# Routing inverse with pair numbers in the one-hots, a fixed first item, and a spare gather in front of each expert loop

**Profiler page.** The page is one execution under the profiler, slowest core; times in us unless marked ns, Lnnn a source line. Parts: engine busy times, 40 slices in busy tenths (PEclk is TensorE's granted clock), DMA queues, the critical chain, the costliest instruction groups (busy, mean ns, idle before and its releaser), DMA issues.

```text
span 318.1 us, 7853 instructions
## 1 busy us (share of the span) xinstructions
PE 288.5 (91%) x2041; PEld 241.5 (76%) x2041; DVE 154.0 (48%) x494; ACT 187.8 (59%) x704; POOL 189.2 (59%) x245
## 2 busy tenths in 40 slices
PE   8794899999999985999999999588799999999984
PEld 5732799999999854566677766343799999999853
DVE  0699212111121208799999999998221111121204
ACT  2863599998776502435544554292699998776300
POOL 6034777777775601865677778224777777776600
PEclk9999699999999999999999999965799999999999
DMA  6954866776774153000000000022866777774166
GB/s 179 306 178 128 246 174 194 192 192 188 204 211 131 41 138 137 1 0 2 0 1 3 0 1 33 4 101 54 252 184 184 194 193 196 202 210 121 41 185 221
DMA packets 23558, 41.53 MB, mean 131 GB/s; under 512 B 4065, under 2 KB 6113, under 8 KB 23522
## 3 DMA queue, kind: packets, MB, share of 16 engines
q1 hardware_dynamic: 19426, 32.68, 36.3%
q0 software_dynamic: 4096, 8.40, 8.6%
HBM read 33.72 MB, written 7.34 MB: 129 GB/s over the span
## 4 chain that ended last, share of the span: by engine, by line
PE 63%; DVE 21%; DMA 5%; issue 4%; POOL 3%; ACT 1%; SPq 1%; DVEq 0%; POOLq 0%; ACTq 0%
PE banks L1076 23%; PE banks L1085 21%; DMA y_back<-y_rows 4%; PE banks L1198 4%; DVE local L935 3%; DVE prod L931 3%; PE banks L984 3%; DVE lo_hot L764 3%; PE banks L1093 2%; PE banks L995 2%; PE banks L1174 2%; DMA y_rows<-y_back,pair_row 1%; POOL y_rows L427 1%; PE banks L1200 1%; SPq L354 1%
## 5 line engine op out<-in xcount | busy, mean ns | idle before, releaser
L567 ACT ACTIVATE h_act<-banks,w1b 128x128 f32<-128x128 f32 x312 | 88.8, 376 | 11.9 <-PE banks L1076 11.6
L1076 PE MATMUL banks<-rows_sb,w1b 128*128 x624 | 86.2, 283 | 4.3 <-ACT rows_sb L558 2.6
L870 DVE SCALAR_TENSOR_TENSOR y_back<-banks,own_item,y_back 128x128 f32 x78 | 27.4, 351 | 123.6 <-PE banks L1085 119.9
L1076 PEld LDWEIGHTS banks<-rows_sb,w1b 128*128 128x128 f32 x624 | 79.1, 199 | 5.5 <-issue 5.5
L1085 PE MATMUL banks<-w,h_act 128*128 x624 | 81.8, 275 | 0.0
L420 POOL DMA_INDIRECT y_back<-xn_rows,src_row x64 | 61.1, 954 | 34.3 <-issue 18.3
L427 POOL DMA_INDIRECT y_rows<-y_back,pair_row x64 | 62.0, 969 | 25.9 <-DVE y_back L870 14.9
L1085 PEld LDWEIGHTS banks<-w,h_act 128*128 128x128 f32 x624 | 75.6, 192 | 0.0
L450 POOL TENSOR_TENSOR kv<-qk,vx 128x1024 f32<-128x1024 f32 x16 | 31.5, 1969 | 17.2 <-DVE qk L888 17.2
L1198 PE MATMUL banks<-kv,tri 128*128 128x384 f32 x64 | 24.8, 510 | 2.0 <-POOL kv L450 2.0
L558 ACT COPY rows_sb<-banks 128x128 f32<-128x128 f32 x64 | 17.1, 267 | 14.5 <-PE banks L1093 12.0
(11 more groups left out here) (201 smaller groups left out, 414.8 us busy)
## 6 DMA issues: line engine op xcount, KB each, us to landing
w1b<-in_W1b SPq DMA_DIRECT2D x78, 258.0 KB
y_back<-y_rows SPq DMA_DIRECT2D x16, 256.0 KB, 5.7
xn_rows<-rows_sb SPq DMA_DIRECT2D x8, 256.0 KB, 2.3
rows_sb<-in_x_T SPq DMA_DIRECT2D x4, 256.0 KB, 4.2
x<-in_x_tiles SPq DMA_DIRECT2D x4, 256.0 KB, 6.6
y_back<-xn_rows,src_row POOLq DMA_INDIRECT x64, 3.5
y_rows<-y_back,pair_row POOLq DMA_INDIRECT x64
out<-x SPq DMA_DIRECT2D x4, 256.0 KB, 2.3
```

The costliest lines, as they stand in the source:

```text
L567: ins = s.activation(h_act[:, i % ACTS, c * P:(c + 1) * P], h_bank(i % RING)[:, c * P:(c + 1) * P], ACT.Gelu_apprx_tanh, bias=w1b[:, i % W ...
L870: v.scalar_tensor_tensor(out=total, in0=y_bank(r), scalar=own_item[:, bass.ds(i, 1)], in1=total, op0=ALU.mult, op1=ALU.add).then_inc(y_sb, 1)
L1076: last = mm(h_bank(r)[:, c * P:(c + 1) * P], w1b[:, q, c * P:(c + 1) * P], xgT[:, bass.ds(at[i][0], P)], start=True, stop=True)
```

**Timings so far.**

| what | us |
|---|---|
| time, median of 3 | 319.09 (318.46 to 319.13) |
| the profiled execution, its own time | 320.24 |
| its span | 318.1 |
| TensorE matmul busy | 288.5 (91%) |
| ScalarE busy | 187.8 (59%) |
| GpSimd busy | 189.2 (59%) |
| VectorE busy | 154.0 (48%) |

**Computes.**

```python
gate_logits = einsum('bsd,de->bse', x, Wg)              # 8 experts
top_w, top_i = jax.lax.top_k(gate_logits, 2)
top_w = softmax(top_w)
...
for i in range(8):
    h = gelu(einsum('bsd,df->bsf', x, W1[i]) + b1[i])   # 128 -> 512
    out_i = einsum('bsf,fd->bsd', h, W2[i]) + b2[i]     # 512 -> 128
    results = results + w_per_expert[..., i:i+1] * out_i
...
x = x + 0.5 * ffn(layernorm(x)); x = x + attention(layernorm(x)); x = x + 0.5 * ffn(layernorm(x))
```

**Modification.** The low one-hots are multiplied by the pair's number (2 x token + k, less 2048) as they are built, so one matrix product gives the pair, and the row is the pair shifted right by one; before, two products gave token and k. ScalarE's groups of one-hots put the number into the high ones instead. Pairs are stored by token, k within token, and loaded back in four transfers instead of eight. The first item is expert 0 with tile 0 always: its weights are loaded ahead, its places are constants, and TensorE waits for the tables behind the first item's product. ScalarE copies the first tile ahead of the gap's exponential in stage 0; in stage 1 GpSimd computes the gap, and ScalarE's exponential stands ahead of the copy. GpSimd issues a gather of 128 rows into a spare tile ahead of each loop's gathers. The groups of one-hots, the norms on ScalarE (11 to 13) and the blank products ahead of the loop (8 to 4) are resized.

```diff
-    ACT_NORMS = 11
-    WARM_COUNTS, WARM_HOTS, WARM_INVERSE, WARM_EXPERTS, WARM_PREFIX = 8, 4, 4, 8, 8
+    ACT_NORMS = 13
+    WARM_COUNTS, WARM_HOTS, WARM_INVERSE, WARM_EXPERTS, WARM_PREFIX = 8, 4, 4, 4, 8
...
-    HOT_GROUPS = ((("v", 16, 24), ("v", 0, 8), ("v", 8, 16), ("v", 24, 32)),
-                  (("a", 22, 27), ("v", 0, 8), ("v", 8, 15), ("a", 27, 32), ("v", 15, 22)))
+    HOT_GROUPS = ((("v", 0, 8), ("v", 8, 16), ("v", 16, 23), ("v", 23, 29), ("v", 29, 32)),
+                  (("v", 0, 8), ("a", 24, 28), ("v", 8, 16), ("a", 28, 32), ("v", 16, 21), ("v", 21, 24)))
...
+                at_least(sp, h_gelu, NS * f)
+                sp.dma_start(w1b[:, 0, :], W1b[0]).then_inc(w1b_in[0], 16)
...
-                for r in range(WEIGHTS):
+                for r in range(1, WEIGHTS):
                     stage(r, r)
...
                 for c in range(NC):
-                    for k in range(TOPK):
-                        sp.dma_start(y_back[:, k, c * CH:(c + 1) * CH, :],
-                                     back_rows[k, :, c * CH:(c + 1) * CH, :]).then_inc(y_loaded[k][c], 16)
+                    sp.dma_start(y_back[:, c * CH:(c + 1) * CH, :, :],
+                                 back_rows[:, c * CH:(c + 1) * CH, :, :]).then_inc(y_loaded[c], 16)
...
+            g.iota(pair_no[:, 0:NT], pattern=[[TOPK, NT]], base=-T, channel_multiplier=KT, **flt).then_inc(consts, 1)
+            g.iota(pair_no[:, NT:], pattern=[[TOPK, NT]], base=1 - T, channel_multiplier=KT, **flt).then_inc(consts, 1)
...
+            def spare_gather():
+                g.indirect_dma_start(
+                    out=spare[:, :], out_offset=None, in_=W2.rearrange("e n d -> (e n) d"),
+                    in_offset=bass.IndirectOffsetOnAxis(ap=row_zero[:, 0:1], axis=0),
+                ).then_inc(spare_in, 16)
...
+            def gap_3():
+                pool.wait_ge(ranks_ready, 4)
...
+                pool.wait_ge(ln3_ready, NC)
+                g.tensor_tensor(gap[:, :], gap[:, :], rstd_3[:, :], ALU.mult).then_inc(gap_ready, 1)
+
+            pool.wait_ge(const_step, 14)
+            spare_gather()
             ffn_moves(0)
...
+            gap_3()
+            pool.wait_ge(hot_ready, len(HOTS[0]) + 2)
+            pool.wait_ge(spare_in, 16)
+            spare_gather()
             ffn_moves(1)
...
+                    act.wait_ge(hi_ready, TOPK * (f + 1))
+                    for q in range(a, b):
+                        ins = s.activation(hi_val[:, q - first, :], hi_hot[:, q, :], ACT.Copy, scale=pair_no[:, q:q + 1])
+                    ins.then_inc(val_ready, 1)
...
+                base = NS * f
+                if f == 1:
+                    gap_weight()
+                rows(0)
+                if f == 0:
+                    gap_weight()
...
-                        ins = v.tensor_scalar(lo_hot[:, q, :], lane_no[:, :], lo_f[:, q:q + 1], None, ALU.is_equal)
+                        ins = v.tensor_scalar(lo_hot[:, q, :], lane_no[:, :], lo_f[:, q:q + 1], pair_no[:, q:q + 1],
+                                              ALU.is_equal, ALU.mult)
...
-                v.tensor_tensor(hi_val[:, half[1], 0, :], hi_val[:, half[1], 1, :], token_no[:, :, :],
-                                ALU.mult).then_inc(val_ready, 1)
-                v.tensor_tensor(hi_val[:, half[0], 0, :], hi_val[:, half[0], 1, :], token_no[:, :, :],
-                                ALU.mult).then_inc(val_ready, 1)
...
+                item(v.tensor_scalar(end_i[:, 0:1], end_i[:, 0:1], float(P), None, ALU.max))
...
-                v.tensor_copy(src_row[:, :], back_bank[:, 0:NL]).then_inc(table_ready, 1)
+                v.tensor_scalar(pair_row[:, :], back_bank, float(T), None, ALU.add).then_inc(pair_ready, 1)
+                dve.wait_ge(pair_ready, f + 1)
+                v.tensor_scalar(src_row[:, :], pair_row[:, :], 1, None, ALU.logical_shift_right).then_inc(table_ready, 1)
...
                 pe.wait_ge(table_ready, f + 1)
                 keep_warm(WARM_EXPERTS)
-                pe.wait_ge(expert_w_ready, f + 1)
-                pe.wait_ge(tiles_ready, f + 1)
-                if f == 0:
-                    pe.wait_ge(w2_in, 16)
...
-                at = {}
+                at = {0: (0, 0)}
...
-                places(0)
+                pe.wait_ge(pair_ready, f + 1)
                 transposed_rows(0)
                 hidden(0)
                 transposed_rows(1)
+                pe.wait_ge(expert_w_ready, f + 1)
+                pe.wait_ge(tiles_ready, f + 1)
+                if f == 0:
+                    pe.wait_ge(w2_in, 16)
+                places(0)
```

More of the change, by code:

```diff
@@ L73, in macaron_kernel @@
     ACTS = 3
-    ITEM_STEPS = 21
+    ITEM_STEPS = 22
     assert D == P and NS % RING == 0 and WEIGHTS % RING == 0 and WEIGHTS % ACTS == 0 and T & (T - 1) == 0
@@ L99, in macaron_kernel @@
         lane_no = sb("lane_no", [P, P], F16)
-        token_no = sb("token_no", [P, NT, NL], F16)
+        pair_no = sb("pair_no", [P, KT])
         own_lane = sb("own_lane", [P, TOPK])
@@ L185, in macaron_kernel @@
         lo_hot = sb("lo_hot", [P, TOPK * NT, P], F16)
-        hi_val = sb("hi_val", [P, TOPK * NT, 2, NL], F16)
+        hi_hot = sb("hi_hot", [P, TOPK * NT, NL], F16)
+        hi_val = sb("hi_val", [P, TOPK * NT - ACT_HOTS[1][0][0], NL], F16)
+        won = sb("won", [P, TOPK, NT, E])
+        won_4 = sb("won_4", [P, TOPK, NT, E // 2])
+        won_2 = sb("won_2", [P, TOPK, NT, E // 4])
         pair_row = sb("pair_row", [P, NL], I32)
@@ L189, in macaron_kernel @@
         top = sb("top", [P, TOPK, NT])
+        row_zero = sb("row_zero", [P, 1], I32)
+        spare = sb("spare", [P, P])
         gap = sb("gap", [P, NT])
@@ L196, in macaron_kernel @@
         h_act = sb("h_act", [P, ACTS, DF])
-        y_back = sb("y_back", [P, TOPK, NT, P])
-        xg = y_back[:, :, :, :].rearrange("p k t d -> p (k t) d")
-        y_sum = y_back[:, :, :, :].rearrange("p k t d -> p (k t d)")
+        y_back = sb("y_back", [P, NT, TOPK, P])
+        xg = y_back[:, :, :, :].rearrange("p t k d -> p (t k) d")
+        y_sum = y_back[:, :, :, :].rearrange("p t k d -> p (t k d)")
         diag = sb("diag", [P, NT, P])
@@ L247, in macaron_kernel @@
             sem, ("att_var", "att_rstd", "ln3_root", "ln3_step", "ln3_ready"))
-        hi_ready = sem("hi_ready")
+        hi_ready, ranks_ready, gap_step, spare_in = map(sem, ("hi_ready", "ranks_ready", "gap_step", "spare_in"))
         inter_ps = sem("inter_ps")
@@ L257, in macaron_kernel @@
         y_ps, y_sb = map(sem, ("y_ps", "y_sb"))
-        y_loaded = [[sem(f"y_loaded{k}_{c}") for c in range(NC)] for k in range(TOPK)]
+        y_loaded = [sem(f"y_loaded{c}") for c in range(NC)]
         xa_sb, xa_ps, xaT_sb, qkv_ps = map(sem, ("xa_sb", "xa_ps", "xaT_sb", "qkv_ps"))
@@ L294, in macaron_kernel @@
         count_bank = banks[:, 1, 0:E]
-        back_bank = banks[:, 0, 0:2 * NL]
+        back_bank = banks[:, 0, 0:NL]
         prefix_bank = banks[:, 0:3, 0:VE // 3 * P]
@@ L349, in _ @@
                 sp.wait_ge(scattered, 16 * NL * (f + 1))
-                back_rows = y_rows[f].rearrange("(k p t) d -> k p t d", k=TOPK, p=P)
+                back_rows = y_rows[f].rearrange("(p t k) d -> p t k d", k=TOPK, p=P)
                 for c in range(NC):
-                    for k in range(TOPK):
-                        sp.dma_start(y_back[:, k, c * CH:(c + 1) * CH, :],
-                                     back_rows[k, :, c * CH:(c + 1) * CH, :]).then_inc(y_loaded[k][c], 16)
+                    sp.dma_start(y_back[:, c * CH:(c + 1) * CH, :, :],
+                                 back_rows[:, c * CH:(c + 1) * CH, :, :]).then_inc(y_loaded[c], 16)
             out_v = out_d[0].rearrange("(t p) d -> p t d", p=P)
@@ L388, in _ @@
             g.iota(lane_no[:, :], pattern=[[1, P]], base=0, channel_multiplier=0, **flt).then_inc(consts, 1)
-            g.iota(token_no[:, :, :], pattern=[[1, NT], [0, NL]], base=0, channel_multiplier=NT, **flt).then_inc(consts, 1)
+            g.iota(pair_no[:, 0:NT], pattern=[[TOPK, NT]], base=-T, channel_multiplier=KT, **flt).then_inc(consts, 1)
+            g.iota(pair_no[:, NT:], pattern=[[TOPK, NT]], base=1 - T, channel_multiplier=KT, **flt).then_inc(consts, 1)
             g.iota(own_lane[:, :], pattern=[[P, TOPK]], base=0, channel_multiplier=1, **flt).then_inc(consts, 1)
@@ L405, in _ @@
             pool.wait_ge(const_step, 13)
+            g.memset(row_zero[:, :], 0).then_inc(const_step, 1)
             g.memset(vx[:, :, :, :], 1.0).then_inc(consts, 1)
@@ L424, in ffn_moves @@
                 pool.wait_ge(pair_ready, f + 1)
+                pool.wait_ge(spare_in, 16 * (f + 1))
                 for i in range(NL):
@@ L437, in reciprocal_root @@
                 g.tensor_tensor(rstd[:, a:b], var[:, a:b], minus_half[:, a:b], ALU.pow).then_inc(att_rstd, 1)
+            def gap_3():
+                pool.wait_ge(ranks_ready, 4)
+                both = logit[:, :, :].unsqueeze(1).to_broadcast([P, TOPK, NT, E])
```

(81 more changed lines are left out.)

**Predicted.** Each expert loop was taken as bound by TensorE once running, so gains lie before its first products and in the loads behind: 1.9 + 1.9 + 0.4 + 0.8 + 0.6 = 5.6 us, 4.9 kept, giving 314.2 us (312.0 to 317.2).

**Outcome.** New time over old: 1.007, so slower.

| | kernel before | changed kernel |
|---|---|---|
| time, median of 29 runs each | 319.0 us | 320.07 us |
| ratio to the kernel before | | 1.007 (1.0043 to 1.0098) |
| the profiled execution, its own time | 320.24 us | 321.49 us |
| its span | 318.1 us | 319.5 us |

The account below looks back on a forecast made before the run.

Parts of the forecast that it names:

- The first item ahead of the tables: From row table to first expert product: fixed expert and place for item 0, copy goes first; about 1.9 us less each stage.
- The routing: Row table's chain: two multiplications fewer, a second operation more; 0.4 us less in the first stage, nothing in the second.
- the way to a slower kernel: In both routings: one-hots with two scalars take twice as long, some 5 and 4 us more, ending near 323 us.
- The clock: No place named: some of the 5.6 us sum lost to the clock or the second item's weights, so 4.9 kept.
- The spare gather: Ahead of each loop's gathers: may take the slow start off the first real one, estimated 0.4 us a stage.
- The loads: Loads of the results behind the expert loops: four instead of eight, about 0.3 us less a stage.

**Why the prediction was wrong.**

The forecast was 314.2 us and faster; measured were 320.07 us and a ratio of 1.007 (1.0043 to 1.0098). The main cause of the outcome is two losses that together exceed the gain: VectorE's one-hots became dearer (most of 2.52 us in the two routings), and TensorE's clock fell to half in front of the attention (2.60 us). Another 0.59 us went in the rest of the attention, for a cause that stays open, and the gains were 4.31 us. With the pair's number moved back into the high one-hots and eight blank products put in front of the attention, and all else of the change left in, the kernel took 315.64 us, 0.9879 of the one before; with the first alone it took 316.94, with the second alone 318.3. So the gains that the forecast saw are there, smaller than it had them: 3.4 us in place of 4.9.

- **The first item ahead of the tables, forecast 1.9 us a stage.** TensorE starts a fixed first item without the tables, and ScalarE's copy for it goes first. Right at its own place: from the row table's start to the first expert product it takes 4.53 and 4.46 us instead of 6.51 and 6.46, so 2.0 us less in each stage. But only 1.60 and 0.98 us were left at the end of the loops, counted from the row table, because TensorE now waits 0.63 and 1.34 us for the third gathered tile ahead of the second item's product. That tile came 3.9 and 3.5 us after its issue; the median of all gathers is 3.6 us, so nothing special need have held it back.
- **The routing, forecast 0.4 us less in the first stage and nothing in the second.** This step failed. The change multiplies the low one-hots by the pair's number in the same instruction and saves two products. The forecast took the two products off the sum but left the price of a one-hot as it was, though it named a dearer one-hot as the way to a slower kernel (at twice the price). Measured: 0.17 us with one operation, 0.23 with two, about 1.35 times the price. The row table came 1.05 us later in the first stage, and the way to it from the ranks grew by 1.47 us in the second. Taking the number out of the low one-hots gave 1.96 us of these 2.52 back in the trace; and the second operation with a column of ones, put into the kernel before, made its tables 1.75 and 1.32 us later and the kernel 0.44% slower.
- **The clock, forecast only as "some will be lost".** The step that failed most: 0.7 us were taken off the sum for the clock or the second item's weights, and the sum ended at the loops and the loads and said nothing of the attention, which the change doesn't touch. There TensorE was idle for 2.81 us in front of the first turn (1.93 before), its granted clock went from 1.00 to 0.50, that is from 2.4 to 1.2 GHz, until about 129 us, and the stretch from the first mixed row to VectorE's first product of the attention grew from 13.04 to 15.64 us. Eight blank products in the gap kept the clock at 1.00 and the stretch at 12.97 us; in the kernel before, the same products changed nothing (0.9999). The Trainium skill, "TensorE: Matmul & The Clock Gate", section "What's actually happening", has the rule that the throttled state is the default and activity releases it; by that rule the trace agrees, with 1.00 in the changed kernel when blank products fill the gap and 0.50 when nothing does.
- **What exactly starts the fall is open.** That the larger loads do, by ending the mix sooner, was a theory that did not hold: with eight loads put back the clock fell too, after an idle time of 2.04 us. With the pair's number moved back it fell as well, after 2.92 us, for a shorter time. The kernel before and the same with two operations kept the clock after 1.93 and 1.54 us. One execution of each was profiled, and no run undid the fixed first item, the gap on GpSimd or the spare gather.
- **The spare gather, forecast 0.4 us a stage.** A gather into an unused tile was to take the slow start off the first real one. There was a slow start, but a small one: the first real gather took 0.96 us on GpSimd in both stages instead of 1.17 and 1.06, so 0.2 and 0.1 us less. From the end of the row table to its start it is 0.77 and 0.79 us instead of 0.91 and 0.80; the 0.91 was not the gather's own, since in the first stage of the kernel before it waited for the rows to be written.
- **The loads, forecast 0.3 us a stage.** Too large in the first stage and too small in the second. From the last expert product to the first mixed row it took 9.49 us instead of 9.74, but with eight loads put back it took 9.49 as well, so the 0.25 us are not the loads'. From the last expert product to the end of the kernel it took 17.01 instead of 18.49 us, 1.48 less, and 19.08 with eight loads put back.

**What to carry to other kernels.**

An operation folded into an instruction that stands many times on the path was not free here: take its price from a row of that very form, and multiply by the count, before counting what it replaces. TensorE can come to stand idle longer in front of a stage that the change does not touch, and the clock's fall there (2.60 us) can cost more than was gained up to there (0.80 us), so the stretch behind a change belongs in the sum, and a few blank products are a cheap trial. Where a wait is taken away, look for the one just behind it: here the third tile took up to half of what the first had given.

**What the runs showed of the hardware.**

A one-hot of 128 x 128 in float16 on VectorE took 0.17 us with one operation and 0.23 us with a second one on a second column, whether that column held numbers or ones. In the second routing VectorE's product of two SBUF tiles of 128 x 256 took 0.67 us in place of 0.42 in every kernel where GpSimd computed the gap beside it. The Trainium skill, "SBUF — State Buffer", section "Who interferes with whom", states that a VectorE instruction with two SBUF inputs contends with a GpSimd instruction that reads SBUF; the trace fits that, and no run moved the gap alone to show it. And the clock at a loop's start differs between executions of the same loop: from the row table to the last expert product of the second stage, the kernel before took 82.17 us in one profiled execution, with the second item's eight products at the low clock (2.05 us), and 80.54 us with blank products in front of its attention and also with the second operation in its one-hots, with those eight products at full clock (1.15 us). So single traces of these kernels can differ by 1.6 us in one loop through the clock alone.
